# Cross attention with a neighbour graph: packed value products, selector row sums, an fp32 spread and a four-block distance buffer

### What is the reference?

```python
Q = (x @ Wq.T + bq).reshape(B, L, NH, HD)
K = (ctx @ Wk.T + bk).reshape(B, Vn, NH, HD)
V = (ctx @ Wv.T + bv).reshape(B, Vn, NH, HD)
scores = einsum('blhd,bvhd->bhlv', Q, K) / sqrt(HD), masked
attn_out = einsum('blhv,bvhd->blhd', softmax(scores), V) @ Wo.T + bo
points = layernorm(x + attn_out) * ln_g + ln_b       # (8, 100, 512)
# graph over the 512 channels of ctx: squared distances over the 1444 rows
idx = top_k(-(sq_n + sq_m - 2 * ctx.T @ ctx), 8)
for i in range(4):
    p = leaky_relu(points)
    points = (w[i] @ p + (w[i] @ gather(p, idx)).sum(neighbours)) / 9 + points
```

### What was edited?

Heads are taken in pairs, so that the value products land packed in the first of two PSUM banks, the second head of a pair in columns 16 to 31 (`v_cur` is zero in the other half). The row sums come from products of the same probabilities with a selector `sum_pick` (32 columns, value 1/32) into the second bank, already with one row per head pair and copy. The reciprocal is taken of that 128x100 tile, and a selector `spread_pick` spreads it in fp32. The column of ones, the evictions `pv`, the compaction and the fp16 halves go. The strips and the distances share one buffer of four blocks, the distances of all four are formed ahead of the second block's MAX8, and `result()` stands ahead of the third block in every batch. GpSimd builds the selectors at the start.

```diff
 QK_UP = 16.0
-REC_UP = 1024.0
 O_UP = 32.0
 VC = 32
+PAIRS = 8
+COPIES = VC // PAIRS
 QC = 3
...
         leads = sb("leads", [P, 2])
-        compact = sb("compact", [P, 2, P])
-        sum_rows = ident[:].rearrange("p (j r) -> p j r", j=GH)[:, :, HD]
+        sum_pick = sb("sum_pick", [P, PAIRS, VC])
+        spread_pick = sb("spread_pick", [P, KC, P])
...
         probs = sb("probs", [P, NH, L])
-        pv = sb("pv", [P, 2, KC * L])
-        rec = sb("rec", [L, NH])
+        rec = sb("rec", [P, L])
...
-        strips = [sb(f"strip{i}", [P, D - i * P]) for i in range(KC)]
+        near = sb("near", [P, KC, D])
+        strips = [near[:, i, i * P:D] for i in range(KC)]
         diag = sb("diag", [P, D])
         sq_half = sb("sq_half", [P, D])
-        near = sb("near", [P, D])
         near8 = sb("near8", [P, NBR])
...
-        rec_wide = lre[:].bitcast(F16).rearrange("l (e n) -> l e n", e=2)
         u_hi = sb("u_hi", [P, KC, L], F16)
...
-        pv_done = [sem("pv_even_done"), sem("pv_odd_done")]
...
             pool.memset(ident_wide[:], 0.0)
-            pool.memset(compact[:], 0.0)
             pool.memset(v_cur[:], 0.0)
...
             pool.tensor_tensor(bias_sel[:], ident[:, 0:2 * KC], ident[:, PART:PART + 2 * KC], ALU.add)
-            pool.memset(v_cur[:, :, HD:HD + 1], 1.0)
-            by_head = ident[:].rearrange("p (j r) -> p j r", j=GH)
-            for e in range(2):
-                c0 = e * GH * HD
-                pool.tensor_scalar(compact[:, e, c0:c0 + GH * HD].rearrange("p (j d) -> p j d", j=GH), by_head[:, :, 0:HD], O_UP / REC_UP, None, ALU.mult)
+            pool.memset(sum_pick[:], 0.0).then_inc(picks_made, 1)
+            pool.wait_ge(picks_made, 1)
+            for i in range(PAIRS):
+                pool.memset(sum_pick[:, i, i * COPIES:(i + 1) * COPIES], 1.0 / O_UP)
+            for t in range(KC):
+                for q in range(GH):
+                    for e in range(2):
+                        r0, c0 = q * VC + (2 * t + e) * COPIES, q * VC + e * HD
+                        pool.tensor_copy(spread_pick[:, t, c0:c0 + HD], ident[:, r0:r0 + 1].to_broadcast([P, HD])).then_inc(picks_made, 1)
...
                     pool.wait_ge(v_ready, before + s + 1)
-                    pool.wait_ge(pv_done[1], before + s)
-                    pool.tensor_copy(v_cur[:, :, 0:HD], v_stash[:, bass.ds(s, 1), :].rearrange("p t (h d) -> p (t h) d", d=HD)).then_inc(v_cur_ready, 1)
+                    pool.wait_ge(pv_done, before + s)
+                    pool.tensor_copy(v_cur[:].rearrange("p (u x) (y d) -> p u (x y) d", x=2, y=2)[:, :, 0::3, :],
+                                     v_stash[:, bass.ds(s, 1), :].rearrange("p t (u e d) -> p (t u) e d", e=2, d=HD)).then_inc(v_cur_ready, 1)
                 if not last:
...
                 sc.wait_ge(strip_done, b * KC + k + 1)
-                sc.activation(strips[k][:], strip_banks[k % 2][:, 0:D - k * P], ACT.Copy).then_inc(strip_ready, 1)
+                sc.activation(strips[k], strip_banks[k % 2][:, 0:D - k * P], ACT.Copy).then_inc(strip_ready, 1)
...
-                    sc.wait_ge(near_ready, b * KC)
+                    sc.wait_ge(marked_ready, b * KC)
                     sc.wait_ge(mirror_done, b * 2)
...
-                    sc.wait_ge(pv_done[1], before + s)
+                    sc.wait_ge(pv_done, before + s)
                     sc.activation(mask_cur[:], mask_col[:, bass.ds(s * B + b, 1)], ACT.Copy).then_inc(mask_cur_ready, 1)
...
                                       bias=mask_cur[:], scale=SCALE / QK_UP ** 2).then_inc(p_ready, 1)
-                if not first:
-                    sc.wait_ge(comp_done, b)
-                for e in range(2):
-                    sc.wait_ge(pv_done[e], before + n)
-                    sc.activation(pv[:, e, :], psK[e][:, 0:KC * L], ACT.Copy).then_inc(pv_ready, 1)
                 if not last:
                     x_turned(b + 1)
-                sc.wait_ge(comp_done, b + 1)
-                if not first:
-                    sc.wait_ge(ctxn32_ready, b)
-                sc.activation(weighted, psA[:, 0:KC * L], ACT.Copy).then_inc(weighted_ready, 1)
+                sc.wait_ge(pv_done, before + n)
+                sc.activation(weighted, psK[0][:, 0:KC * L], ACT.Copy).then_inc(weighted_ready, 1)
                 if not last:
...
-                    tiles = None
                     v.wait_ge(sums_done, b + 1)
-                    v.reciprocal(rec[:], psS[0][0:L, 0:NH]).then_inc(rec_ready, 1)
-                    v.wait_ge(rec_ready, b + 1)
-                    if not first:
-                        v.wait_ge(spread_done, b)
-                    leads, rests_of = (rec_wide[:, e, :].rearrange("p (h d) -> p h d", d=HD) for e in range(2))
-                    v.tensor_scalar(leads, rec[:].unsqueeze(2).to_broadcast([L, NH, HD]), REC_UP, None, ALU.mult).then_inc(rec_wide_ready, 1)
-                    v.wait_ge(rec_wide_ready, b * 2 + 1)
-                    v.scalar_tensor_tensor(rests_of, rec[:].unsqueeze(2).to_broadcast([L, NH, HD]), REC_UP, leads,
-                                           ALU.mult, ALU.subtract).then_inc(rec_wide_ready, 1)
-                    if not last:
-                        tiles = tiles_of(v, b + 1)
+                    v.reciprocal(rec[:], psK[1][:, 0:L]).then_inc(rec_ready, 1)
                     v.wait_ge(spread_done, b + 1)
...
                                     ALU.subtract).then_inc(ctxn_ready, 1)
-                    return tiles
...
                 v.wait_ge(sq_ready, b + 1)
+                def distances(i):
+                    lower = i * P
+                    v.wait_ge(mirror_done, b * 2 + 2)
+                    if i:
+                        o = (0, 0, P, 0)[i]
+                        v.tensor_tensor(near[:, i, 0:lower], psG[i // (KC - 1)][:, o:o + lower], sq_half[:, 0:lower], ALU.subtract)
+                    v.wait_ge(strip_ready, b * KC + i + 1)
+                    v.tensor_tensor(near[:, i, lower:D], strips[i], sq_half[:, lower:D], ALU.subtract).then_inc(near_ready, 1)
                 for i in range(KC):
-                    lower = i * P
-                    if i == KC - 1 and not last:
-                        tiles = result()
-                    if i:
-                        v.wait_ge(mirror_done, b * 2 + (1 if i < KC - 1 else 2))
-                        o = (0, 0, P, 0)[i]
-                        v.tensor_tensor(near[:, 0:lower], psG[i // (KC - 1)][:, o:o + lower], sq_half[:, 0:lower], ALU.subtract)
-                    v.wait_ge(strip_ready, b * KC + i + 1)
-                    v.tensor_tensor(near[:, lower:D], strips[i][:], sq_half[:, lower:D], ALU.subtract).then_inc(near_ready, 1)
+                    if i < 2:
+                        for j in (0,) if i == 0 else range(1, KC):
+                            distances(j)
+                    if i == 2:
+                        result()
+                        if not last:
+                            tiles = tiles_of(v, b + 1)
                     v.wait_ge(near_ready, b * KC + i + 1)
                     carried(v)
-                    v.max(near8[:], near[:]).then_inc(near8_ready, 1)
+                    v.max(near8[:], near[:, i, :]).then_inc(near8_ready, 1)
                     v.wait_ge(near8_ready, b * KC + i + 1)
                     carried(v)
-                    v.match_replace(marked[:], near8[:], near[:], TAKEN).then_inc(marked_ready, 1)
+                    v.match_replace(marked[:], near8[:], near[:, i, :], TAKEN).then_inc(marked_ready, 1)
                     v.wait_ge(marked_ready, b * KC + i + 1)
                                            ALU.is_equal, ALU.add).then_inc(adj_ready, 1)
-                if last:
-                    result()
                 if not last:
...
             pe.wait_ge(sideT_ready, 1)
+            pe.wait_ge(picks_made, 1 + KC * GH * 2)
...
-                        pe.wait_ge(pv_ready, b * 2)
+                        pe.wait_ge(weighted_ready, b)
+                        pe.wait_ge(rec_ready, b)
...
-                    for g in [*range(0, NG, 2), *range(1, NG, 2)]:
-                        pe.wait_ge(p_ready, at * NG + g + 1)
-                        for j in range(GH):
-                            last = nc.tensor.matmul(psK[g % 2][VC * j:VC * j + VC, (g // 2) * L:(g // 2) * L + L], v_cur[:, g * GH + j, :],
-                                                    probs[:, g * GH + j, :], start=False, stop=False, skip_group_check=True)
-                        if g >= NG - 2:
-                            last.then_inc(pv_done[g % 2], 1)
+                    for t in range(KC):
+                        pe.wait_ge(p_ready, at * NG + 2 * t + 2)
+                        for e in range(2):
+                            for q in range(GH):
+                                h = t * 2 * GH + 2 * q + e
+                                nc.tensor.matmul(psK[0][VC * q:VC * q + VC, t * L:t * L + L], v_cur[:, h, :],
```

(36 more changed lines are left out.)

### Where does the old version spend its time?

How to read it: one execution, slowest core, us unless ns; L and a number is a source line. 1 busy time by engine, 2 the same in 40 slices (tenths; PEclk the granted TensorE clock), 3 DMA queues, 4 the chain that set the end, 5 groups by cost and what they waited for, 6 DMA issues and landing times.

```text
span 591.4 us, 14888 instructions
## 1 busy us (share of the span) xinstructions
PE 532.3 (90%) x5480; PEld 395.5 (67%) x5481; DVE 418.6 (71%) x843; ACT 239.5 (41%) x447; POOL 191.6 (32%) x158
## 2 busy tenths in 40 slices
PE   3698799999799999999978997999799998999876
PEld 1387667667587677766766676657675766767655
DVE  5857876867867755586688668875877598864744
ACT  0246457414464217741454125521562155422521
POOL 8700222906070022281607142532435051501000
PEclk9999989999799999999989998999989999999979
DMA  7930003312212000312121203030303030000000
GB/s 256 320 123 2 1 1 106 92 43 66 56 51 84 0 3 11 104 55 79 39 79 34 100 14 104 28 106 0 117 28 106 0 117 16 0 1 15 1 0 16
DMA packets 18660, 35.10 MB, mean 59 GB/s; under 512 B 1660, under 2 KB 1760, under 8 KB 18636
## 3 DMA queue, kind: packets, MB, share of 16 engines
q1 hardware_dynamic: 18636, 34.78, 18.1%
HBM read 33.14 MB, written 1.64 MB: 59 GB/s over the span
## 4 chain that ended last, share of the span: by engine, by line
PE 66%; DVE 17%; issue 12%; ACT 2%; DMA 1%; DVEq 1%; POOL 1%; ACTq 0%; POOLq 0%; SPq 0%
PE psK L1065 10%; PE psS L1065 10%; PE psB L1046 8%; PE psK L1160 6%; PE psA L1034 4%; PE psK L1169 4%; DVE tile_max L836 3%; DVE near L914 3%; PE psS L1301 3%; PE psS L1255 2%; DVE marked L920 2%; PE psG L1012 2%; PE psS L1190 2%; PE psK L1267 2%; DVE lre L767 1%
## 5 line engine op out<-in xcount | busy, mean ns | idle before, releaser
L426 POOL TENSOR_TENSOR ctx_lo<-ctx,ctx_hi 128x1536 f16<-128x1536 f32 (+2 forms) x37 | 96.2, 2623 | 1.0 <-DVE ctx_hi L694 1.0
L1065 PE MATMUL psK<-ctx_hi 128*128 128x256 f16 (+1 forms) x176 | 58.1, 330 | 14.1 <-POOL ctx_lo L426 14.0
L487 POOL TENSOR_TENSOR diag<-strip,ident_half 128x128 f32<-128x128 f32 x32 | 17.7, 558 | 153.4 <-ACT strip L546 153.4
L1065 PE MATMUL psK<-ctx_lo,ctx_hi 128*128 128x256 f16 (+1 forms) x176 | 58.1, 330 | 0.0
L1065 PE MATMUL psK<-ctx_hi,ctx_lo 128*128 128x256 f16 (+1 forms) x176 | 58.0, 330 | 0.0
L554 ACT ACTIVATE u_hi<-psA 128x400 f16<-128x400 f32 x28 | 14.1, 504 | 99.0 <-PE psA L1034 98.9
L774 DVE TENSOR_TENSOR u_lo<-psA,u_hi 128x400 f16<-128x400 f32 x28 | 16.1, 575 | 47.3 <-ACT u_hi L554 47.3
L497 POOL TENSOR_TENSOR rstd<-moments,power 100x1 f32<-100x1 f32 x8 | 4.4, 555 | 126.1 <-DVE moments L942 126.1
L647 ACT ACTIVATE probs<-psS,mask_cur 128x400 f32<-128x400 f32 x72 | 40.0, 595 | 12.8 <-PE psS L1259 12.8
L836 DVE TENSOR_REDUCE tile_max<-psS 100x4 f32<-100x512 f32 x48 | 30.9, 686 | 18.7 <-PE psS L1190 18.3
L1065 PE MATMUL psS<-ctx_hi 128*128 128x128 f16 (+1 forms) x176 | 43.8, 273 | 0.0
(11 more groups left out here) (279 smaller groups left out, 1406.5 us busy)
## 6 DMA issues: line engine op xcount, KB each, us to landing
ctx<-in_ctx SPq DMA_DIRECT2D x23, 768.0 KB, 4.7
ctx<-in_ctx SPq DMA_DIRECT2D x7, 512.0 KB
xq<-in_x SPq DMA_DIRECT2D x8, 200.0 KB
xr<-in_x SPq DMA_DIRECT2D x8, 200.0 KB
out<-pts SPq DMA_DIRECT2D x8, 200.0 KB
ctx<-in_ctx SPq DMA_DIRECT2D x21, 72.0 KB
k_stash<-in_L_xattn_Wq SPq DMA_DIRECT2D x1, 1024.0 KB, 9.8
k_stash<-in_L_xattn_Wk SPq DMA_DIRECT2D x1, 1024.0 KB, 12.0
```

The lines of the kernel that those rows point to most:

```text
L426: pool.tensor_tensor(ctx_lo[0:rows, i + t0:i + t1, :], landing(c, o)[0:rows, t0:t1, :], ctx_hi[0:rows, i + t0:i + t1, :], ALU.subtract).th ...
L1065: last = nc.tensor.matmul(strip_banks[k % 2][:, 0:D - k * P], left[:, c, k * P:k * P + P], right[:, c, k * P:D], start=i + j == 0, stop=False)
```

### What were the times without the change?

| what | value |
|---|---|
| median of the runs | 594.18 us |
| span of the profiled execution | 591.4 us |
| busy: TensorE / its weight loads / VectorE | 532.3 / 395.5 / 418.6 us |
| busy: ScalarE / GpSimd | 239.5 / 191.6 us |
| chain that ended last | TensorE 66%, VectorE 17%, issue 12% |
| tiles in the attention loop, by batch | 2, 1, 3, 1, 1, 1, 1, 2 |
| one block of neighbours: MAX8, MATCH_REPLACE8, `adj` (undisturbed) | 0.69, 0.68, 0.69 us |
| one block's two subtractions, second to fourth block | 0.28 + 0.54, 0.42 + 0.41, 0.55 + 0.28 us |
| compaction product, 128x400 fp32, mean of one | 541 ns |
| VectorE's wait before the first maxima of the next batch, after the first / the third batch | 0.40 / 0.64 us |
| eight query products 128x100 f16 of a one-tile batch, in the first / second half | 0.52 / 0.87 us |

### Faster or slower?

Change in run time: +1.4%.

The changed kernel took 602.82 us (median of four runs, 601.54 to 604.17) against 594.47 us of the kernel before beside it. The ratio is 1.0139, with a 95% interval of 1.0105 to 1.0172: slower by 8.35 us. The span of the profiled execution went from 591.4 to 599.5 us. TensorE's busy time hardly moved (532.3 to 535.0 us), VectorE's fell (418.6 to 416.8 us) and ScalarE's fell (239.5 to 232.5 us). Taken together the busy times hardly changed, so most of the added time is waiting.

What follows compares the result with a forecast made beforehand. It took waits to set the time: TensorE idling for the spread in one-tile batches, VectorE idling in several-tile ones. Several tiles lose 8.1 us, one-tile batches win 4.0 us, sum 4 us slower: 597.8 us, range 590.5 to 602.5 us.

Steps and rivals of the forecast that it cites:

- two blocks to finish instead of one: VectorE after the late normalisation, several-tile batches: two neighbour blocks left instead of one (none in the last batch), 2.1 us each.
- Selector products: TensorE: 32 added products per tile, shaped like the value products, 1.58 us each tile; hidden behind VectorE in one-tile batches.
- The 2.3 us that the removed evictions and products were to give back per batch: Between last value product and reciprocal: evictions, row-sum products and compaction removed, making the context's normalisation 2.3 us earlier per batch.
- forecast 0.9, 2.4 and 0.9 us: Several-tile batches: context normalised late by 0.9 us with two tiles and 2.4 us with three.
- Reciprocal and spread: Normalisation: 100-column reciprocal estimated at 0.9 us, fp32 spread 1 us; before, reciprocal and widening 1.6 us, spread 0.53 us.
- Batches with several tiles: First, third and last batch: late normalisation and postponed neighbour blocks, less slack, cost 1.9, 3.0 and 3.2 us: 8.1 us.
- slack of 2.28 us: Last batch, at the last z: the slack against which the late normalisation and two postponed blocks were set.
- One-tile batches: Five batches: spread begins some 1.5 us earlier, z moves only 0.2 us; 0.8 us won before the maxima each, 4.0 us.
- The strongest way to the other side: One-tile batches win full 1.5 us and TensorE keeps higher clock in query products: five times 2.5 us, giving 590 us.

### Why was the prediction right in direction and wrong in size?

The forecast was 597.8 us (590.5 to 602.5), slower by 3.6 us; measured were 602.82 us, slower by 8.35 us and just outside the range. The direction was right, and so were the two mechanisms named: selector products that stand in series in the batches with several tiles, and blocks of neighbours postponed behind a late reciprocal. The step that failed is the list of what VectorE has to do behind the reciprocal: it counted "two blocks to finish instead of one" and put the load of the next batch's tile counts at nothing. That load measured 0.72 to 0.92 us of idle VectorE in each of seven batches, 6.0 us in all, more than the 4.75 us that the forecast fell short.

**The main cause.** The changed kernel is slower because two things were put where they cost time, of about equal size. One is the table load, two register values that VectorE reads before the next batch; it now stands behind the normalisation, where VectorE sets the pace. The other is the selector products, 1.38 us more of TensorE per tile. Moving the load alone back brought the changed kernel from 1.0139 to 1.0050 of the time before; in the kernel before with only VectorE's half of the change (four-block distances, the earlier normalisation) the same move brought 1.0057 to 0.9958; and in the changed kernel without selector products 1.0050 to 0.9935. In each pair the 95% intervals lie apart. Three pairs say 0.9 to 1.15%, some 5.3 to 6.8 us. Leaving the selector products out brought 1.0139 to 1.0050 too, and with the load put back 1.0050 to 0.9935.

The parts add up. Starting from 1, VectorE's half without the load gains 0.42%; the products' half (packed value products, selectors, fp32 spread in place of evictions, compaction and fp16 spread) then costs 0.92%; the load costs 0.89%: together 1.39%. Before the change the load cost nothing that shows, because it ran inside the 0.9 us that VectorE waited for the spread.

| | load in the wait | load behind the normalisation |
|---|---|---|
| VectorE's half only | 0.9958 | 1.0057 |
| whole change | 1.0050 | 1.0139 |
| whole change without selector products (row sums left out) | 0.9935 | 1.0050 |

The eight batches attend over 2, 1, 3, 1, 1, 1, 1 and 2 tiles, numbered from 0. What follows goes, where nothing else is said, by one trace of either kernel and by the stretches between two batches' `neg_maxT`, the negated score maxima.

**Selector products, forecast 1.58 us per tile.** Measured 1.38 us: near, and on the low side. That they hide in one-tile batches and stand in series elsewhere was right; the reciprocal of batch 2 came 23.30 us after `neg_maxT` instead of 21.22 us. The 2.3 us that the removed evictions and products were to give back per batch come to 2.1, 2.1 and 1.4 us in batches 0, 2 and 7, by how late the reciprocal came (0.7, 2.1 and 1.4 us) against 1.38 us per tile. The normalisation came 0.5, 1.8 and 1.3 us late, forecast 0.9, 2.4 and 0.9 us.

**Reciprocal and spread, estimated 0.9 and 1 us.** The reciprocal of 100 columns took 0.78 us. The fp32 spread took 1.11 us at 2.4 GHz but 2.00 us at 1.2 GHz, where the old fp16 spread took 0.52 and 0.85 us. The second value was not in the estimate, and two of the five one-tile batches had it. What the fp32 spread costs by itself was not tried.

**Batches with several tiles, forecast 1.9, 3.0 and 3.2 us, 8.1 us in all.** Measured 2.65, 5.79 and 2.74 us in batches 0, 2 and 7, 11.2 us. The first two forecasts are short by the load, 0.72 and 0.91 us; batch 2 also holds 1.7 us of lower clock at the start of the Gram strips, behind an idle time of 1.55 us. In the run with the load moved back that batch's strips kept the clock, but the next three batches lost it at the same place, 1.7 us each, so this part moves from run to run and no run isolates it. The forecast's 3.2 us for the last batch do not follow from its own terms: 0.9 us late and two blocks of 2.1 us against a slack of 2.28 us give 2.8 us at most. That the `z` of that batch did come 3.2 us later is luck.

**One-tile batches, forecast 4.0 us won.** Measured 2.8 us. The spread was to begin 1.5 us earlier and began 2.35 us earlier. The forecast let `z`, the projection with its residual, move by 0.2 us towards the front; with the load it moved by 0.2 to 0.3 us the other way in batches 1, 3 and 5, and by 1.1 to 1.2 us in the two batches whose spread ran at 1.2 GHz. With the load moved back and the spread at 2.4 GHz, `z` of batches 1, 4, 5 and 6 stood 0.5 to 0.8 us nearer the front than before the change, so here too the load is what turned the step over. Still the next batch's maxima began 1.1 to 1.9 us earlier in batches 1, 3 and 5, and 0.4 us earlier in batch 4 (0.8 us later in batch 6), because the wait for TensorE in front of them went away. With the reciprocal and the normalisation (`result()`) put back ahead of the fourth block of neighbours, the load in the wait in both, these batches took 8.0 us longer, with lapses of the clock on both sides, so the early place is a gain there; in the batches with several tiles it costs 3.2 us.

**The strongest way to the other side.** It asked for TensorE to keep the higher clock in the second half of the query products, for 12.5 us in all. It did in three of the five one-tile batches, against one before the change, but the five won 2.8 us, since VectorE was then the engine that set the pace: its maxima began without a wait.

**The sum.** The forecast's own terms, 8.1 us lost and 4.0 us won, give 4.1 us; the 3.6 us it named are a little less. With the 6.0 us of the load they would be 10.1 us against 8.35 us measured, so the other terms together were somewhat too dear.

On the clock, the Trainium skill, page "TensorE: Matmul & The Clock Gate", section "HAM oscillation — how this bites in real kernels", says that an engine that waits between bursts of products can find the next burst at half speed. The traces agree in kind: the spread took 1.11 or 2.00 us, and in the kernel without selector products, with idle times of 2.06 and 1.57 us in front of it instead of 0.69 and 1.57 us, it took 2.00 us in each of the one-tile batches.

What stays open: the size of the clock's share in the medians. Single executions differ by one to three such lapses of 1.5 to 1.7 us, some of them ahead of the first `neg_maxT` where nothing of the loop was changed, and the median of the kernel without selector products came from runs between 594.55 and 601.04 us. Leaving the selector products out gave 5.3 and 6.8 us where 1.38 us for each of the seven tiles in series would be 9.7 us; in the traces the lower clock and a `ctxn_hi` that ScalarE wrote 1.1 to 1.5 us late in two batches stand against the rest, and no run parts the two.

### What carries over to other kernels?

When an operation is moved, list the small ones that travel with it: here a register load beside a wait was free, and the same load on the engine that sets the pace cost its full time in every iteration. A piece of work that is deferred behind a late result is cheap only where the engine was not already idle before it; with trip counts that differ between iterations, count the short and the long ones apart. And a product taken off TensorE can be worth less than its time when what remains is short bursts with waits between them.

### What did the runs show of the hardware?

- Loading two register values from a table left VectorE idle for 0.72 to 0.92 us between two instructions, in seven of seven places; in the kernel before with VectorE's half of the change alone it was 0.72 to 0.93 us.
- A reciprocal of 100x32 fp32 took 0.35 us and one of 128x100 took 0.78 us, so 6.3 ns for each further column. The Trainium skill, page "VectorE: DVE Perf Modes", section "First, the fixed hardware budget", says that a reciprocal is an iterative division with a repeat count of 8. If that meant eight cycles per column at the 0.96 GHz that the same page gives, it would be an estimated 8.3 ns per column; the trace shows less, and the trace decides.
- The same eight instructions of the fp32 spread took 1.11 us in one batch (granted clock 1.00) and 2.00 us in the next (0.50), behind the same idle time of 1.57 us.
